# Four graph layers: counts become the standing operand, features the moving one, and the linear part goes ahead of the sum

### Which function is being tuned?

```python
# GCN, W1 and W2 (the kernel uses one aggregation for both)
out = segment_sum((x @ W)[src] * dinv[src] * dinv[dst], dst) + b    # with self-loops
# SAGE, three times
agg = jax.ops.segment_sum(x[src], dst)
h = (agg / max(deg, 1)) @ Wl.T + bl + x @ Wr.T
# last
h = x @ W + b
out = segment_sum(h[col], row) / deg
```

### What was edited?

The stage that stores the counts now keeps them in 5 blocks of 640 columns rather than 10 of 320. A 128 x 128 piece of counts stands in TensorE and 512 columns move: for one source tile the high and the low part of 256 features side by side. Per layer that is 5 x 5 x 25 = 625 matmuls into five PSUM banks, one for each destination tile of the block. The first five source tiles of a block and its last five are run destination by destination, the 15 between them source by source. The ring has 11 slots of one source tile each.

The sum comes out with nodes in the partitions, and VectorE adds the high and the low half of the bank. The left linear part of layers 2 to 4 is applied ahead of the aggregation, in one product with the right one (512 columns; 256 ahead of layer 4, and for the last stage W3); features and weights are split in a rounded high part and a low remainder for it, in three matmuls for each half of the features. The GCN layer keeps its linear part behind the sum and turns the sum first (`ta`). The self-loops become a multiply-add. The loops over blocks are written out.

```diff
-        ring = sb("ring", [P, B, TB, NW])
+        ring = sb("ring", [P, SLOTS, BW])          # SLOTS = 11, BW = 640
...
-            for a in range(TB):
-                for h in range(KD):
-                    q = 2 * w + h
...
-                    for x, part in enumerate(X):
-                        mm = pe.matmul(banks[q][:, 0:NW],
-                                       part[:, TB * i + a, h * P:(h + 1) * P].bitcast(dt),
-                                       ring[:, slot, a].bitcast(dt),
-                                       start=first and x == 0, stop=last and x == 1)
+        def load_counts(sp, m):
+            b, a = m // T % B, m % T
+            sp.dma_start(ring[:, m % SLOTS], counts_v[b, :, a:a + 1, :].rearrange("p a c -> p (a c)")
+                         ).then_inc(s_A[m % SLOTS], 16)
...
+        def add_tile(pe, k, b, i, a, dt):
+            m, n = (k * B + b) * T + a, k * T + b * TB + i
+            if i == 0:
+                pe.wait_ge(s_A[m % SLOTS], 16 * (m // SLOTS + 1))
+                if k > 0 and b == 0:
+                    pe.wait_ge(S["cp"], (k - 1) * T + a + 1)
+                    pe.wait_ge(S["vt"], (k - 1) * T + a + 1)
+            if a == 0:
+                wait(pe, S["ev"], n - TB + 1)
+            mm = pe.matmul(psum[i].rearrange("p (w c) -> p w c", w=2),
+                           ring[:, m % SLOTS, i * P:(i + 1) * P].bitcast(dt),
+                           parts[sides(k)[0]][:, :, a].bitcast(dt), start=(a == 0), stop=(a == T - 1))
...
+        def unit(pe, k, b, u, dt):
+            if TB <= u < EARLY:                    # EARLY = 20
+                for i in range(TB):
+                    add_tile(pe, k, b, i, u, dt)
+            else:
+                i, a0 = (u, 0) if u < TB else (u - EARLY, EARLY)
+                for a in range(a0, a0 + TB):
+                    add_tile(pe, k, b, i, a, dt)
...
-                                       high/low part, ident_r ...          # itself(), layer 1
+                            ch.link(v.scalar_tensor_tensor(tmp, own[:, t], dinv[:, t:t + 1], U[:, 0:D],
+                                                           ALU.mult, ALU.add))
+                            v.tensor_tensor(tile[:, i], tmp, U[:, D:2 * D], ALU.add).then_inc(S["ev"], 1)
...
-                            for h in range(KD):
-                                mm = pe.matmul(bV[i % 2][:, D:2 * D], hT[:, i % 2, h], w_r[:, h],
-                                               start=(h == 0), stop=(h == KD - 1))
+                            to, cols = bY[:, 0:width(k)], slice(0, width(k))     # 512, k == 3: 256
+                            for h in range(KD):
+                                pe.matmul(to, xh, wh, start=(h == 0), stop=False)
+                                pe.matmul(to, xh, wl, start=False, stop=False)
+                                mm = pe.matmul(to, xl, wh, start=False, stop=(h == KD - 1))
...
+                        ch.link(v.scalar_tensor_tensor(tmp, U[:, 0:D], inv_dst[:, t:t + 1], R[:, t],
+                                                       ALU.mult, ALU.add))
+                        v.scalar_tensor_tensor(tile[:, i], U[:, D:2 * D], inv_dst[:, t:t + 1], tmp,
+                                               ALU.mult, ALU.add).then_inc(S["ev"], 1)
...
+                        v.tensor_tensor(xT_l[:, buf(k, n)].bitcast(F32R), by_half(bT), xT_h[:, buf(k, n)],
+                                        ALU.subtract).then_inc(S["xl"], 1)
```

More of the change, by code:

```diff
@@ L940, in build @@
         own = sb("own", [P, T, D])
-        w_l = sb("w_l", [P, KD, 2 * D])
-        w_r = sb("w_r", [P, KD, D])
+        w_raw, w_h, w_lo = (sb(n, [P, KD, 2 * D]) for n in ("w_raw", "w_h", "w_lo"))
         bias_l = sb("bias_l", [P, 2, D])
@@ L955, in build @@
         KINDS = ["gcn", "sage", "sage", "last"]
-        banks = psum[0:4]
-        high, low = [parts[0][:, 0]], [parts[0][:, 1]]
+        UNITS, EARLY = T, T - TB
         sides = lambda k: (k % 2, 1 - k % 2)
[L961 to L974, removed]
-                for h in range(KD):
[L976 to L980, removed]
@@ L1102, in body @@
                                         ALU.is_equal)
-                        before = words[u // 4] >> 6
+                        before = (words[u // 4] >> 6) & 127
                         if u % 4:
@@ L1144, in ahead @@
                 def ahead(dt):
[L1146 to L1152, removed]
+                    pe.wait_ge(s_turns, BK + 2)
+                    for u in range(EARLY):
+                        if u < TB:
+                            pe.wait_ge(s_high, TB)
+                            pe.wait_ge(s_low, TB)
+                        else:
+                            pe.wait_ge(s_high, u + 1)
+                            pe.wait_ge(s_low, u + 1)
+                        unit(pe, 0, 0, u, dt)
                 pe.wait_ge(s_most, 2)
@@ new lines, in build @@
+            tile = T_buf[:, 0:TB * D].rearrange("p (i c) -> p i c", i=TB)
+            xT_h, xT_l = xT[:, 0:2], xT[:, 2:4]
+            bias_r, tmp, aux, aT_row = (T_buf[:, (TB + j) * D:(TB + j + 1) * D] for j in range(4))
+            aT = aT_row.rearrange("p (k n) -> p k n", k=KD)
+            buf = lambda k, n: 0 if k == 0 else n % 2
+            bT, bL, bY = psum[5][:, 0:D], psum[6], psum[7]
+            by_half = lambda X: X.rearrange("p (k n) -> p k n", k=KD)
+            LEFT = [wview(Wl[0]), wview(Wl[1]), wview(Wl[2])]
@@ new lines, in build, with at @@
+            RIGHT = [wview(Wr[0]), wview(Wr[1]), wview(Wr[2])]
+            BIAS = [bl[0], bl[1], bl[2], b3]
+            width = lambda k: 2 * D if k < 3 else D
+            normed_before = lambda k, t: t if k == 0 else T + t
+            Y = lambda k, part, t: parts[sides(k)[1]][:, part, t]
+            def at(**steps):
+                order = {}
+                for what, units in steps.items():
+                    for i, u in enumerate(units):
+                        order.setdefault(u, []).append((what, i))
+                return order
@@ new lines, in build @@
+            STEADY = {
+                "gcn": at(pr=[8, 12, 16, 19, 22], tr=[6, 10, 14, 17, 20], ta=[0, 4, 8, 12, 15], lin=[1, 5, 9, 13, 16]),
+                "sage": at(tr=[1, 5, 9, 13, 17], pr=[3, 7, 11, 15, 19]),
+                "last": at(tr=[5, 9, 13, 16, 19], pr=[7, 11, 15, 18, 21]),
+            }
+            OVER = {
+                "gcn": at(pr=[7, 10, 13, 16, 19], tr=[5, 8, 11, 14, 17], ta=[0, 3, 6, 9, 12], lin=[1, 4, 7, 10, 13]),
+                "sage": at(tr=[0, 3, 6, 9, 12], pr=[2, 5, 8, 11, 14]),
+            }
@@ new lines, in build @@
+            V_ORDER = {
+                "gcn": "n0 l0 n1 y0 l1 n2 y1 l2 n3 y2 l3 n4 y3 l4 y4".split(),
+                "sage": "l0 y0 l1 y1 l2 y2 l3 y3 l4 y4".split(),
+                "last": "n0 l0 n1 y0 l1 n2 y1 l2 n3 y2 l3 n4 y3 l4 y4".split(),
+            }
+            A_ORDER = {
+                "gcn": "g0 s0 o0 g1 x0 s1 y0 o1 g2 x1 s2 y1 o2 g3 x2 s3 y2 o3 g4 x3 s4 y3 o4 x4 y4".split(),
+                "sage": "x0 y0 x1 y1 x2 y2 x3 y3 x4 y4".split(),
+                "last": "s0 o0 x0 s1 y0 o1 x1 s2 y1 o2 x2 s3 y2 o3 x3 s4 y3 o4 x4 y4".split(),
+            }
@@ new lines, in build @@
+            P_LAST = ("00 01 02 03 tr0 04 pr0 05 06 tr1 10 pr1 11 tr2 12 pr2 13 tr3 14 pr3 15 tr4 16 pr4").split()
+            A_LAST = ("00 01 02 03 s0 o0 x0 04 s1 y0 o1 05 06 x1 s2 10 y1 o2 11 x2 s3 12 y2 o3 13 x3 s4 14 y3 o4 15 "
+                      "x4 16 y4").split()
+            rows_v = counts_v.rearrange("b p a c -> p a b c")
+            landing = lambda z: B if z == 0 else 0
+            rows = [ring[:].rearrange("p s c -> p (s c)")[:, first * BW:first * BW + NP] for first in map(landing, (0, 1))]
@@ new lines, in build, with load_rows @@
+            pieces = lambda z: len(range(landing(z), 4 * B * T, SLOTS))
+            def load_rows(eng, n, z):
+                for i, blocks in enumerate((slice(0, 2), slice(2, B))):
+                    eng.dma_start(rows[z].rearrange("p (b c) -> p b c", b=B)[:, blocks],
+                                  rows_v[:, bass.ds(n, 1), blocks, :].rearrange("p a b c -> p (a b) c")
+                                  ).then_inc(s_A[landing(z) + i], 16)
+            f_tmp, f_out = tile[:, 0:2], tile[:, 2:4]
@@ L1367, in build @@
+            SUMS = 4 * T
             f_o = [sem(f"f_o{i}") for i in range(2)]
-            half = lambda X: X[:].rearrange("p a c -> p (a c)")[:, 0:T * P].rearrange("p (s n) -> p s n", s=T)
-            AT_exact = [half(high[1]), half(low[1])]
+            bU = [psum[4], psum[6]]
+            half = lambda X: X.rearrange("p a c -> p (a c)")[:, 0:T * P].rearrange("p (s n) -> p s n", s=T)
+            AT_exact = [half(parts[1][:, w]) for w in range(2)]
             R_all = R[:].rearrange("p a c -> p (a c)").rearrange("p (z s n) -> p z s n", z=2, s=T)
@@ L1426, in _ @@
-                    for z in range(2):
-                        sp.wait_ge(S["pc"], HB * (B - 1) * 4 - (B - 1) + 2 * z + 2)
```

(234 more changed lines are left out.)

337 lines of the change are left out of this document (67 added, 270 removed), and 4 rows, old and new, of the table LAST.

### What does the profiler show before the change?

How to read it: one execution, slowest core, us unless ns; L and a number is a source line. 1 busy time by engine, 2 the same in 40 slices (tenths; PEclk the granted TensorE clock), 3 DMA queues, 4 the chain that set the end, 5 groups by cost and what they waited for, 6 DMA issues and landing times. The chain is left out here.

```text
span 3707.1 us, 68629 instructions
## 1 busy us (share of the span) xinstructions
PE 3298.7 (89%) x19277; PEld 2783.2 (75%) x19278; DVE 2156.1 (58%) x5404; ACT 1576.1 (43%) x3210; POOL 1363.5 (37%) x1410
## 2 busy tenths in 40 slices
PE   7688888888888888888888889899999999999999
PEld 6466766777767666767676766777888999999888
DVE  7566666666666665666666668899444211124422
ACT  2344545554555444555454547777111111111244
POOL 2556666666666555666665422222000000000000
PEclk9799999999999999999999989999999999999999
DMA  4444444444444433444444368888755666666465
GB/s 159 138 124 129 129 129 130 136 132 126 134 133 134 124 119 118 129 132 132 135 125 120 97 190 254 253 263 264 228 176 176 205 210 211 205 218 203 144 206 163
DMA packets 288343, 605.46 MB, mean 163 GB/s; under 512 B 38577, under 2 KB 195850, under 8 KB 288266
## 3 DMA queue, kind: packets, MB, share of 16 engines
q1 hardware_dynamic: 170848, 321.14, 28.0%
q0 software_dynamic: 73216, 232.67, 20.7%
q10 hardware_dynamic: 44202, 50.63, 4.0%
HBM read 493.97 MB, written 110.32 MB: 163 GB/s over the span
## 5 line engine op out<-in xcount | busy, mean ns | idle before, releaser
L998 PE MATMUL bank<-ring,parts 128*128 128x320 f32 x4000 | 641.6, 316 | 5.4 <-issue 2.5
L998 PEld LDWEIGHTS bank<-ring,parts 128*128 128x128 f32 x4000 | 595.1, 188 | 16.3 <-issue 10.9
L679 PE MATMUL bank<-w2h,hidden2h 108*128 108x256 f32 x1248 | 421.0, 337 | 143.1 <-DVE rows_out L906 112.0
L624 POOL DMA_INDIRECT msgs<-rows_out,sidx x416 | 427.5, 1028 | 306.9 <-PE bank L712 157.4
L617 POOL DMA_INDIRECT p_in<-p_tab,gidx x416 | 402.1, 967 | 289.2 <-issue 125.6
L617 POOL DMA_INDIRECT q_in<-q_tab,gidx x416 | 408.7, 982 | 231.3 <-issue 116.1
L679 PE MATMUL bank<-hidden1h,w1h 128*108 128x512 f32 x936 | 422.1, 451 | 23.7 <-DVE hidden2l L867 22.0
L679 PEld LDWEIGHTS bank<-w2h,hidden2h 108*128 108x128 f32 x1248 | 248.6, 199 | 194.0 <-DVE rows_out L906 142.4
L680 PE MATMUL bank<-hidden1l,w1h 128*108 128x512 f32 x936 | 382.6, 409 | 0.1
L681 PE MATMUL bank<-hidden1h,w1l 128*108 128x512 f32 x936 | 380.0, 406 | 0.0
L681 PE MATMUL bank<-w2h,hidden2l 108*128 108x256 f32 x1248 | 366.1, 293 | 4.2 <-issue 4.1
(11 more groups left out here) (243 smaller groups left out, 6137.6 us busy)
## 6 DMA issues: line engine op xcount, KB each, us to landing
ring<-counts SPq DMA_DIRECT2D x250, 800.0 KB, 4.3
R_buf<-msgs SPq DMA_DIRECT2D x544, 130.0 KB, 3.0
counts<-cells ACTq DMA_DIRECT2D x125, 320.0 KB, 3.4
eT<-in_edge_T SPq DMA_DIRECT2D x104, 256.0 KB
p_in<-p_tab,gidx POOLq DMA_INDIRECT x416
q_in<-q_tab,gidx POOLq DMA_INDIRECT x416
msgs<-rows_out,sidx POOLq DMA_INDIRECT x416
p_tab<-p_out SPq DMA_DIRECT2D x25, 208.0 KB, 1.9
```

Of the source, the lines that this page charges most:

```text
L624: pool.indirect_dma_start(out=msgs[:], in_=rows_out[:, z, c], in_offset=None, out_offset=bass.IndirectOffsetOnAxis(ap=sidx[:, z, c:c + 1], ...
L679: pe.matmul(out, lh.bitcast(F32R), rh.bitcast(F32R), start=first, stop=False)
L998: mm = pe.matmul(banks[q][:, 0:NW], part[:, TB * i + a, h * P:(h + 1) * P].bitcast(dt), ring[:, slot, a].bitcast(dt), start=first and x == ...
```

### How long did it take before?

| | |
|---|---|
| time, median of 3 | 3272.42 us (3272.2 to 3273.52) |
| span of the profiled execution | 3707.1 us |
| instructions | 68629 |
| busy TensorE matmul / weight load | 3298.7 us (89%) / 2783.2 us (75%) |
| busy VectorE / ScalarE / GpSimd | 2156.1 us (58%) / 1576.1 us (43%) / 1363.5 us (37%) |
| mean granted TensorE clock | 0.959 |
| HBM traffic over the span | 163 GB/s |

### Did it help?

New time over old: 0.9917, so faster.

| | before | after |
|---|---|---|
| time, median | 3272.93 us (3272.20 to 3273.52, 4 runs) | 3245.71 us (3244.28 to 3247.51, 4 runs) |
| ratio | | 0.9917, 95% interval 0.9903 to 0.9931 |
| profiled span | 3707.1 us | 3245.8 us |
| from the first aggregation matmul to the end | 1071.0 us | 1043.7 us |

The kernel is 27 us faster (0.8%), not 127. The profiled execution of the kernel before was held up in its edge stage, ahead of the code that the change touches (layer 1 begins at 2636 us, after the change at 2202 us); the timed runs are not, so the two traces are compared from the first aggregation matmul on. There the difference is 27.3 us, the measured one.

The account below looks back on a forecast made before the run. The prediction took TensorE to bound the four layers and summed 3272 - 90 (aggregation and identity matmuls) - 47 (tile steps) + 10 (waits) = 3145 us, between 3085 and 3210, with chance 0.92 for faster.

Parts of the forecast that it names:

- The aggregation, forecast at -72 us: Aggregation matmuls of the four layers: 2500 x 0.228 = 570 us stand against 642 us before.
- The new price: Aggregation matmul of 512 moving columns: at most 287 ns where alternating with short matmuls, estimated 228 ns with loads hidden.
- a 320-column matmul costs 160 ns, and the load seems to set the pace: Old aggregation: 641.6 / 4000 = 160 ns a matmul, with weight loads back to back at 147 ns seeming to set the pace.
- The tile steps, forecast at -47 us: Linear parts per tile: layers 2 and 3 together 36 us less, layer 4 28 us less, layer 1 17 us more.
- The self-loops, forecast at -18 us: Identity matmuls beside the aggregation: they go too, about 18 us, within the 90 us less.
- The waits, forecast at +10 us at layer edges: Layer edges: more VectorE work for each tile and a longer chain through transpose, rounding, remainder and product, 10 us more.
- The rival that was named for slower: Longer ScalarE and VectorE chain stalls TensorE 1.6 us at each of 100 tiles, 160 us, about 3295 us; slower had chance 0.05.
- The one for a small gain: Aggregation: 512 columns cost 256 ns, the old price by column, so only the tile steps gain; no chance of its own.
- DMA: Counts transfers: same bytes in less time, some 240 GB/s where 207 took a 0.64 share; eleven slots should hold that.

### Why was the prediction wrong?

**The main cause.** TensorE is the limit of the four layers before and after, and it charges by the columns that move. The turned aggregation moves the same 320,000 columns a layer (1000 x 320, 625 x 512), so the wider form gains almost nothing: the median step from one matmul's start to the next went from 147 ns to 232 ns, 0.459 and 0.453 ns a column. The old form cut to 256 columns took 120 ns a matmul and 113 us less in all, with every matmul and load in place; the new form cut to 384 took 174 ns. A straight line through the four widths leaves about 7 ns for a matmul whatever its width, some 11 us for the 1500 that went.

**The aggregation, forecast at -72 us, gave -4 in the trace (594.3 to 590.6 us), and -8 by its steps alone.** The new price came out well (228 ns, measured 232), though the forecast named no row for it beyond an upper bound of 287. The step that failed is "a 320-column matmul costs 160 ns, and the load seems to set the pace". The 160 is busy time divided by the count; that also holds the latency at the end of each run and the end of the tile step ahead of it. The step in the timeline row was 150, the median is 147. A price taken off at 160 and put on at a pure step of 228 makes a gain out of two ways of counting: of the 72 us, 54 lie between 642 and 4000 x 0.147 = 588, another 10 between 570 and 2500 x 0.232 = 580, and only 8 are left. The statement that weight loads stand back to back at 147 ns was true and meant nothing: with 256 columns the same loads followed at 120 ns.

**The tile steps, forecast at -47 us, gave -12.** The same fault. The plain products were priced at 256 to 267 ns an instruction, and a transpose at 192; their steps are 215 and 109. Eight plain instructions are 1.7 us a tile, not 2.1, and the six rounded matmuls of 512 columns take 1.40 us, as forecast (1.37). Layer 3 gained 10.8 us where 18 were forecast, part of it waits that are gone; layer 4 gained 21.3 where 28 were; it is the only layer whose new product, the one for the last stage, has 256 columns (the product ahead of layer 4 is made in layer 3 and has 512). Layer 1 was forecast 17 us dearer and layer 2 18 us cheaper; together they are 20 us dearer, of which some 12 us are waits that follow the rounded products (the third of these takes 15.7 and 16.9 us with what follows it, its two neighbours 9.3 and 11.7 each). Layer 4's gain and layer 1's loss belong together: the left product of each later layer is now made one layer earlier.

**The self-loops, forecast at -18 us, were about right.** 15.1 us in the trace; the kernel before with these matmuls left out took 12 us less (9 to 16).

**The waits, forecast at +10 us at layer edges, were smaller in sum and lay elsewhere.** TensorE's idle time in the four layers grew from 13.2 to 16.5 us: 7.8 us more in layers 1 and 2, 4.5 us less in layers 3 and 4, where the waits of the old right product (13.8 us in all, with those behind the last sum) are gone. The new ones stand in layer 1, where ScalarE holds the copy of a turned sum behind a copy that waits for VectorE; with that order changed alone the kernel took 3233.8 us, 12 us less. The stretch behind the last sum adds 2.4 us, part of the forecast's edges.

**The rival that was named for slower** (a longer chain that stalls TensorE at every tile) came in part, and only in the tile steps of layer 1: in layers 3 and 4 TensorE is busy in 186.20 of 186.20 and 170.06 of 170.10 us. The one for a small gain, 512 columns at the old price by column, was the right one. It stood in the text as an aside, without a time; with the forecast's own other terms it would have given 3272 - 18 - 47 + 10 = 3217 us, above the forecast's range and still too fast, and with the tile steps at their measured steps (8 us less in layers 2 and 3 each, 25 less in layer 4, 19 more in layer 1) 3272 - 18 - 22 + 10 = 3242 us, against 3245.7.

**DMA** was judged rightly: layer 4 drew 241 GB/s with no wait for counts to be seen.

### What carries over to other kernels?

Before a matmul is reshaped, count its moving columns: with the same columns and the loads hidden, fewer and wider matmuls gained next to nothing here. Three rounded matmuls in place of a plain float32 product gained a little: by their steps 0.35 us in place of 0.43 for 256 columns. Take old and new prices in the same way, from start to start inside a run of the timeline; busy time by count adds the end of every run, the first step behind another line can hold the end of that line, and busy times of alternating lines cannot be added at all. And where a queue in order serves two chains, put the copy whose input is ready ahead of the one that waits.

### What did the runs show of the hardware?

Medians, start to start, for rounded float32 with a new 128 x 128 weight load for every matmul, at a granted clock of 1.00 (the 2.4 GHz level): 120 ns for 256 columns, 147 for 320, 174 for 384, 232 for 512, or 0.45 to 0.47 ns a column. A plain float32 instruction of 256 columns steps at 215 ns, nearly the price of 512 rounded ones. The Trainium skill (TensorE: Matmul & The Clock Gate, section Back-to-back issue gap) gives N / 2.4 + 2.5 ns for the isolated gap of a single matmul, about 216 ns for 512 columns; the measured step is 7% above it, and 7 to 10% at the other widths. The same section names about 131 ns for 512 columns in a sustained stream of loads and matmuls; this case's streams do not agree: 232 ns in the median of both runs with 512 columns, and no single step of the aggregation under 223 ns.
